# Graph attention layers: VectorE adds a pair's sums 16 pairs behind its gathers instead of 14

**Profile.** One profiled execution on the slowest core, in us unless ns is written; L12 is line 12 of the kernel. 1 busy time (PEld: TensorE's weight loads), 2 busy tenths in 40 slices (PEclk: granted clock), 3 DMA queues, 4 the chain that ended last, 5 costly groups with the idle time before them and its releaser, 6 DMA issues. The chain is left out here.

```text
span 2339.5 us, 54431 instructions
## 1 busy us (share of the span) xinstructions
PE 1748.3 (75%) x11132; PEld 1403.5 (60%) x11133; DVE 1476.8 (63%) x4530; ACT 949.0 (41%) x2663; POOL 1279.0 (55%) x1385
## 2 busy tenths in 40 slices
PE   3269999999995899796667776666664776667773
PEld 1118888888884677583256665555523665555662
DVE  5444555555555999814467777777655677777775
ACT  2243333333333788532244334444332444444332
POOL 2247767677772000010477777777416777777770
PEclk9588999999997999997767567868675556665565
DMA  4249999999994788500455555555214444444441
GB/s 132 105 138 256 269 263 268 266 270 269 270 266 150 222 259 259 161 0 15 136 145 145 143 144 145 147 145 147 69 51 135 135 133 133 132 132 132 133 120 41
DMA packets 271995, 379.07 MB, mean 162 GB/s; under 512 B 101961, under 2 KB 172061, under 8 KB 270757
## 3 DMA queue, kind: packets, MB, share of 16 engines
q0 software_dynamic: 59904, 165.79, 26.6%
q1 hardware_dynamic: 177728, 144.85, 22.6%
q10 hardware_dynamic: 34229, 67.06, 7.8%
HBM read 286.92 MB, written 90.53 MB: 161 GB/s over the span
## 5 line engine op out<-in xcount | busy, mean ns | idle before, releaser
L1237 POOL DMA_INDIRECT edge_got<-gather_dram,edge_index x832 | 804.1, 966 | 259.3 <-issue 224.8
L1300 PE MATMUL edge_sum<-edge_got,edge_sum_hot 128*128 128x136 f32 (+1 forms) x1664 | 437.5, 410 | 238.6 <-DVE edge_got L1419 187.2
L1300 PEld LDWEIGHTS edge_sum<-edge_got,edge_sum_hot 128*128 128x128 f32 x1664 | 348.0, 289 | 281.3 <-issue 266.8
L1001 POOL DMA_INDIRECT score_got<-gather_dram,score_index x416 | 393.6, 946 | 161.2 <-issue 107.8
L1258 PE MATMUL edge_dst<-sums_table,edge_pick_hot 128*128 x2496 | 333.1, 285 | 80.1 <-DVE edge_prod L1361 59.2
L1258 PEld LDWEIGHTS edge_dst<-sums_table,edge_pick_hot 128*128 128x128 bf16 x2496 | 269.6, 130 | 134.2 <-issue 100.7
L1109 DVE TENSOR_TENSOR score_got<-score_dst,score_got 128x512 f32<-128x512 f32 x208 | 144.0, 692 | 264.0 <-PE score_dst L1034 250.9
L1361 DVE TENSOR_TENSOR edge_prod<-edge_dst,edge_got 128x512 f32<-128x512 f32 x208 | 143.6, 690 | 220.7 <-DMA edge_got<-gather_dram,edge_index 200.1
L1331 ACT ACTIVATE edge_away<-keep_node_row,keep_neg_local 128x128 f32<-128x128 f32 x832 | 265.1, 391 | 0.0
L1318 ACT ACTIVATE edge_weight_row<-edge_diff 128x128 f32<-128x128 f32 (+1 forms) x52 | 16.1, 309 | 582.2 <-DVE edge_diff L1408 582.2
L1060 PE MATMUL score_gate<-first_wg,score_hid_t 128*128 128x128 f32 x1664 | 237.0, 286 | 0.7 <-ACT score_hid_t L1082 0.7
(11 more groups left out here) (342 smaller groups left out, 2685.1 us busy)
## 6 DMA issues: line engine op xcount, KB each, us to landing
payload_dram<-score_got ACTq DMA_DIRECT2D x208, 257.0 KB
agg_pay<-payload_dram SPq DMA_DIRECT2D x208, 257.0 KB
edge_pick_hot<-hot_dram SPq DMA_DIRECT2D x208, 128.0 KB
score_local<-local_dram SPq DMA_DIRECT2D x104, 128.0 KB
hot_dram<-score_hot SPq DMA_DIRECT2D x104, 128.0 KB
edge_got<-gather_dram,edge_index POOLq DMA_INDIRECT x832
score_attr<-attr_dram SPq DMA_DIRECT2D x416, 24.0 KB
attr_dram<-stack_parts ACTq DMA_DIRECT2D x8, 1171.9 KB
```

The source lines that it names most:

```text
L1001: nc.gpsimd.indirect_dma_start(got[:, k, j, :], None, c.gather_dram[layer][:, :], bass.IndirectOffsetOnAxis(ap=index[:, k // 2, k % 2 * 2 ...
L1237: nc.gpsimd.indirect_dma_start(got[:, k, j, :], None, c.gather_dram[layer][:, :], bass.IndirectOffsetOnAxis(ap=index[:, k // 2 % 6, at:at ...
L1300: last = nc.tensor.matmul(p_sum[k % 4][:, j * F:(j + 1) * F], sum_hot[:, k // 2 % 4, at * P:(at + 1) * P], got[:, k, j, D:W], start=True, ...
```

**Old kernel.**

| what | value |
|---|---|
| median of 3 runs | 2342.71 us |
| profiled execution: own time / span | 2341.38 us / 2339.5 us |
| busy over the span: PE, DVE, ACT, POOL | 75%, 63%, 41%, 55% |
| `add` matmuls, line 1300, both layers | 437.5 us busy, 238.6 us idle before them, of which 187.2 until the weighing, line 1419 |
| `accumulate`, line 1437, the first sums | 119.8 us busy, 98.3 us idle before them, of which 50.5 until the matmul, line 1300 |
| stretch 1680 to 1700 us (end of layer 1) | PE 12.93, DVE 11.10, ACT 6.92, POOL 0.00 us busy; TensorE clock granted 0.50 |

**Task.**

```python
q, k, v = x @ Wq + bq, x @ Wk + bk, x @ Wv + bv          # per node, split in heads
alpha = einsum('ehc,ehc->eh', q[dst], k[src]) / sqrt(ch)
m     = segment_max(alpha, dst)
ea    = exp(alpha - m[dst])
denom = segment_sum(ea, dst)
out   = segment_sum(ea / (denom[dst] + eps) * v[src], dst) + (x @ Ws + bs)
```

**Change tried.** In the list of VectorE's stages of `edge_layer`, which both attention layers use, `accumulate` runs 16 pairs behind instead of 14, and the depth of VectorE's pipeline goes from 14 to 16. Weighing stays at 12, TensorE's `add` at 14, and ScalarE's stages are the same.

```diff
-            skewed(dve, [(14, accumulate), (12, at_quad(weigh)), (4, at_block(running_top)), (3, at_block(scan_rows)),
-                         (2, at_block(scan_steps)), (1, at_quad(reduce_scores)), (0, at_quad(combine))], 14, BODY)
+            skewed(dve, [(16, accumulate), (12, at_quad(weigh)), (4, at_block(running_top)), (3, at_block(scan_rows)),
+                         (2, at_block(scan_steps)), (1, at_quad(reduce_scores)), (0, at_quad(combine))], 16, BODY)
```

**Outcome.** Change in run time: -0.69%.

The changed kernel took 2325.78 us (median of 6 runs, 2323.12 to 2332.43) against 2341.7 us for the kernel before on the same chip: a ratio of 0.9931, 95% interval 0.9913 to 0.9949, or 15.9 us less. The profiled executions have spans of 2321.3 us after and 2339.5 us before; the one after took 2323.12 us, the fastest of its six runs, so that the traces lie 18.2 us apart where the medians lie 15.9.

What follows compares the result with a forecast made beforehand. GpSimd's gathers were taken to pace layers 1 and 2, so only the layer ends gain: 4.1 us from three turns plus about 1.0 us, 5.1 us a layer; 2342.7 - 10.2 = 2332.5 us, range 2327 to 2340.

Steps and rivals of the forecast that it cites:

- VectorE's waits in the steady part: Steady part of layers 1 and 2: adding two pairs later removes VectorE waits that are hidden behind gathers, and wins nothing.
- the first weighing of the last block starts sooner: End of each layer: VectorE no longer waits 1.16 us for a matmul first, so this weighing starts about 1.0 us sooner.
- layer 2's last gather comes near 2287.5: End of layer 2: looks like layer 1's, with sums ending some 27 us after the last gather.
- the length of a turn: After each layer's last gather: a turn shrinks from 3.52 to about 2.15 us, TensorE's own time; three turns save 4.1 us.
- its starting value of 2342.7: Whole kernel: the time before the change, from which the forecast subtracts 10.2 us.
- 1.25 us a gather whatever VectorE does: Layers 1 and 2: each of GpSimd's 832 gathers takes 966 ns plus some 0.3 us gap, independent of VectorE.

**Why the prediction was wrong in size, and right about the place.**

**The main cause.** The gain comes from the end of each attention layer, after the last gather. Before, VectorE added a pair's result, waiting for its matmul, ahead of weighing the next two pairs, and TensorE waited for that weighing; with the additions two pairs later the two work at once. From the start of the last gather to the final addition layer 1 went from 29.2 to 22.3 us and layer 2 from 28.6 to 21.4, together 14.0 us of the 15.9 by which the median fell (2341.7 to 2325.8). A kernel that adds later only after the last pair took 2328.5 us against 2342.3, nearly all of it; one that adds later only while gathers come took 2341.55 us, no different from before.

**Right: hardly a gain from VectorE's waits in the steady part.** The prediction held that the waits taken out of VectorE while gathers still come are hidden. Of the 50.5 us that the additions had waited for TensorE all but 1.3 went, and VectorE's wait for gathered rows rose from 200.1 to 223.3 us. The later additions confined to that part gave a ratio of 1.0003 (0.9987 to 1.0019), though its trace has ends that are 3.7 us longer, which can hide a gain of that size; see the last wrong step.

**Right: the first weighing of the last block starts sooner.** Forecast 1.0 us a layer. In layer 1 it came 1686.25 - 1684.90 = 1.35 us after the copy of the weights began, and now comes 1681.87 - 1681.48 = 0.39 us after: 0.96 us, and in layer 2 1.2. The prediction also guessed that layer 2's last gather comes near 2287.5 and the sums end 27 us later; it came at 2285.51, and the end took 28.6 us. Nothing in the sum hung on that.

**Wrong: the length of a turn.** In a turn VectorE weighs two pairs and TensorE does their eight matmuls. The prediction shrank it from 3.52 us to 2.15, TensorE's own time, and held VectorE's 1.6 us for hidden under it: 4.1 us for three turns of a layer. Measured, the first and the last weighing of the last block in layer 1 stood 1696.83 - 1686.25 = 10.58 us apart and now stand 1687.21 - 1681.87 = 5.34, turns of 3.53 and 1.78 us, a saving of 5.2; in layer 2 it was 10.2 and is 5.1 us. The term that was mis-sized is TensorE's own time. The 2.15 us are the length of a burst that stands alone, with the lead of its first matmul and the tail of its last. In the unbroken row of the kernel after, matmuls start 0.227 us apart at the same granted clock of 0.50, eight in 1.81 us. (All 32 took 6.50 us, 1.63 for eight, but the last of them ran at the higher clock.) At 1.81 us TensorE and VectorE are nearly level. Stretches of the kernel after (PE, PEld, DVE, ACT and POOL busy, granted clock) and VectorE's one wait between those two weighings show it; PEld is TensorE's loading of weights:

```profile
1683.00:1684.00 1.00, 1.00 (x6) 1.00 (x6) 1.00 (x3) 1.00 (x3) 0.00 (x0) 0.50 0.00 0
...
1685.00:1686.00 1.00, 1.00 (x7) 1.00 (x6) 1.00 (x4) 1.00 (x3) 0.00 (x0) 0.50 0.00 0
...
1688.00:1689.00 1.00, 0.97 (x8) 0.99 (x8) 0.83 (x4) 0.00 (x0) 0.00 (x0) 1.00 0.00 0
```

```profile
1686.79 0.29 DVE L1437 TENSOR_TENSOR sums_sum<-sums_sum,edge_sum 128x136 f32 x1 [0.16 <-PE edge_sum L1300]
```

VectorE's own work in a turn is 1.54 us, and 2.09 in the one with the two scalings at the start of a block. So the two engines share the limit: in layer 1 VectorE waited 0.16 us for TensorE, and in layer 2, once the clock had risen, TensorE was idle 0.23 and 0.36 us before its last two bursts while VectorE did not wait. ScalarE was busy as well, but its last one-hot matrix was ready at 1687.51, half a microsecond before the burst that reads it; that it sets no limit was not tested by a run.

**Not foreseen: the clock at the end.** Before, TensorE's granted clock was 0.50, the 1.2 GHz level, through all the turns of both ends; the same holds for the kernel that adds later only while gathers come and so has the same turns. With the matmuls in one row it rose to 1.00, the 2.4 GHz level, at about 1687 in layer 1 and 2291 in layer 2. The last eight matmuls took 1.17 us instead of 2.15 in layer 1 and 1.13 instead of 2.06 in layer 2. From the last weighing to the final addition layer 1 needs 2.94 us instead of 3.72 and layer 2 2.88 instead of 3.58, a gain that the prediction had at zero. The clock gives more than this, but VectorE's additions behind the last burst take back 0.2 us (0.96 us from its end to the final addition, before 0.74).

Added up, the ends gave 10.3 us from the turns (forecast 8.2), 2.3 ahead of the first weighing (forecast 2.0) and 1.5 behind the last one (forecast nothing), 14.0 us where 10.2 were forecast: 2341.7 - 14.0 = 2327.7, where the forecast stood at 2332.5 (3.8 us of the difference are the ends, 1.0 its starting value of 2342.7). This alone would have stayed just inside the range, whose floor was 2327.

**Wrong: 1.25 us a gather whatever VectorE does.** The gap between gathers is indeed 0.30 us and never a wait. But a gather that starts while VectorE's weighing runs takes up to 1.5 us instead of 0.946, and how often this happens shifts with VectorE's schedule: over 1.2 us took 33 of 832 before, 22 after, 58 with the additions 15 pairs behind. The two stretches of gathers came out 3.3 us shorter after than before, and the traces of the other kernels fall in line: three kernels that add 14 pairs behind while gathers come (before, and those that differ only at the ends) took 1055.1, 1056.7 and 1054.9 us for both stretches together, the two that add 16 behind there 1051.8 and 1051.5. So the later additions seem to win some 3 us in the steady part, not by their waits but by the gathers they happen not to stretch, and this took the median, which is 1.9 us below what the ends explain, out of the range. The size is not settled: it rests on these five traces, and the two with 16 behind are each of their kernel's fastest run.

**What to carry to other kernels.**

In a software pipeline an addition that waits for another engine, placed ahead of the work which that engine needs next, costs nothing while something slower paces the loop and a whole turn of both engines after the last input; read the drain of each pipeline by itself, and give it a lag of its own if the steady part prefers another. Take a streamed engine's time from groups that stream, at the same clock: a burst of eight matmuls that stands alone (2.15 us) overstates its share of a row (1.81 us, both at the granted clock of 0.50). Where GpSimd's gathers set the pace, look at the greatest gather beside the median, and at what VectorE runs with two SBUF operands when the long ones start.

**What the runs showed of the hardware that was not expected.**

- An indirect gather of GpSimd takes 0.946 us, and longer if VectorE's multiplication of two SBUF operands (706 ns) is running as it starts: 1.44 us right behind the multiplication's start, 1.25 with 0.2 to 0.3 us of it gone, 0.95 with 0.6 us gone. One that started 0.23 us ahead of it took 0.94 us. All 58 gathers over 1.2 us of one kernel were of this kind; none was over 0.96 us under a reduction or under a product with one operand in PSUM. One gather, of 1.63 us in the kernel with a lag of 15 only at the ends, began 0.10 us ahead of a multiplication and stays unexplained.
- With this multiplication gone, 416 gathers take 519.5 us in either layer, against 530.3 and 524.7 us in the kernel before: the gathers that set the pace of the two layers lose 16.1 us to that one instruction.
- Adding 15 pairs behind, between two lags that differ by 16 us, was no better than 14: 2341.6 us against 2342.3. Its ends were half way, at 24.8 us between 29.2 and 22.3, and its gathers were the longest of all.
